# Output bias row moved from an elementwise add on Pool into the output product on TensorE

## The edit

The third bias row is split in three bf16 parts, as the two rows of the first stage are, and each bank of the output product is opened by a bf16 matmul of a matrix of ones with these parts (rows 0, 32 and 64 of a 128-row operand that is zero elsewhere), which puts the bias row on every atom. The four float32 products then accumulate on it. Pool's `add_bias` and its semaphore go; `times_u` signals VectorE directly.

```diff
-        brows = sb("brows", [128, 2, 4, F], bf16)
+        brows = sb("brows", [128, 3, 4, F], bf16)
...
-                                        op=ALU.mult).then_inc(s_xm, 1)
-
-            def add_bias(i, q):
-
-                pool.wait_ge(s_xm, 2 * i + q + 1)
-                nc.gpsimd.tensor_tensor(out=x_nat[:, q, :, :], in0=x_nat[:, q, :, :],
-                                        in1=brow[:, 2, :].unsqueeze(1).to_broadcast((128, TILES, F)),
-                                        op=ALU.add).then_inc(s_xu, 1)
+                                        op=ALU.mult).then_inc(s_xu, 1)
...
                 for q in range(2):
                     normalise(i - 1, q)
-                for q in range(2):
-                    add_bias(i, q)
...
             chained(nc.vector.tensor_tensor(out=brow[:, 2, :], in0=ps[:, 7, 256:384], in1=brow[:, 2, :], op=ALU.add))
+            value = brow[:, 2, :]
+            for a in range(3):
+                chained(nc.vector.tensor_copy(part[:, 0, :], value))
+                nc.vector.tensor_copy(brows[32 * a:32 * a + 1, 2, :, :],
+                                      part[32 * a:32 * a + 1, 0, :].unsqueeze(1).to_broadcast((1, 4, F)))
+                if a < 2:
+                    chained(nc.vector.tensor_tensor(out=rest[:, 0, :], in0=value, in1=part[:, 0, :],
+                                                    op=ALU.subtract))
+                value = rest[:, 0, :]
...
             def output(i, q, h):
                 n = PER * i + 2 * (STEPS - 3) + q
                 pe.wait_ge(s_u, 2 * n + h + 1)
-                for j in range(4):
-                    c = 4 * h + j
-                    last = nc.tensor.matmul(ps[:, 4 * q + 2 + h, j * F:(j + 1) * F], uf[:, q, c * 128:(c + 1) * 128],
-                                            wo[:, :], start=True, stop=True)
-                last.then_inc(s_o, 1)
+                biased(ps[:, 4 * q + 2 + h, :], 2, uf[:, q, h * HALF:(h + 1) * HALF], wo[:, :]).then_inc(s_o, 1)
```

More of the change, by code:

```diff
@@ L212, in gnn_kernel @@
         s_mv = sem("mean_var_ready")
-        s_xm = sem("x_times_u")
         s_xu = sem("x_part_ready")
@@ L516, in _ @@
                         times_u(0, q)
-                    for q in range(2):
-                        add_bias(0, q)
             def pair(i, last=False):
@@ L688, in _ @@
                 chained(nc.vector.tensor_copy(part[:, :, :], value[:, 0:2, :]))
-                nc.vector.tensor_copy(brows[32 * a:32 * a + 1, :, :, :],
+                nc.vector.tensor_copy(brows[32 * a:32 * a + 1, 0:2, :, :],
                                       part[32 * a:32 * a + 1, :, :].unsqueeze(2).to_broadcast((1, 2, 4, F)))
```

## The program it belongs to

```python
xa = ssp(x)
g = rbf @ W_k2f
xi = ssp(xa @ W_i + b_i)
xj = segment_sum(g * ssp(xa @ W_j + b_j)[idx_j], idx_i)
m = xi + xj
for l in range(3):
    y = ssp(m)
    m = m + (ssp(y @ W_res1[l] + b_res1[l]) @ W_res2[l] + b_res2[l])
m = ssp(m)
r = u * x + (m @ W_out + b_out)
out = layernorm(x + r)          # over the 128 features, no scale or shift
```

## Where the time went without the edit

| what | value |
|---|---|
| three timed runs | 2413.06, 2415.85, 2416.81 us; median 2415.85 |
| span of the profiled execution, the only time it has | 2422.8 us |
| busy over the span | PE 84%, PEld 51%, DVE 71%, ACT 83%, POOL 73% |
| busy in 1200 to 1800 us | PE 558.18, PEld 255.89, DVE 474.21, ACT 587.82, POOL 488.50 of 600 us; granted clock 1.00 |
| Pool's add of the bias row, L477 | 98 times, 2380 ns each, 230.9 us busy |
| output products, L1042 | 1568 matmul records, 199.1 us busy |
| the chain that ended last | ACT 36% of the span, PE 19%, issue 7% |
| split of two bias rows in three bf16 parts, DVE L688 to L692 | 22.59 to 25.66 us |

### One profiled run, no edit

The page is one execution under the profiler, slowest core; times in us unless marked ns, Lnnn a source line. Parts: engine busy times, 40 slices in busy tenths (PEclk is TensorE's granted clock), DMA queues, the critical chain, the costliest instruction groups (busy, mean ns, idle before and its releaser), DMA issues.

```text
span 2422.8 us, 40512 instructions
## 1 busy us (share of the span) xinstructions
PE 2031.6 (84%) x9092; PEld 1235.6 (51%) x9187; DVE 1712.8 (71%) x4297; ACT 2011.3 (83%) x3726; POOL 1771.1 (73%) x1931
## 2 busy tenths in 40 slices
PE   2338888888878769999999999999999999999995
PEld 1337778888877634444444444444444444444442
DVE  2236676666766547777777788877777777777885
ACT  1236777777776569999999999999999999999995
POOL 3027777777777648888888788888888888888876
PEclk8679998899998889999999999999999999999998
DMA  9988787777887733333333333333333333333331
GB/s 341 425 333 210 207 215 208 205 196 209 213 210 196 178 110 131 128 128 128 127 138 133 135 139 137 132 139 139 139 139 139 135 130 127 128 126 133 139 130 61
DMA packets 160414, 406.44 MB, mean 168 GB/s; under 512 B 43848, under 2 KB 71246, under 8 KB 155790
## 3 DMA queue, kind: packets, MB, share of 16 engines
q1 hardware_dynamic: 125902, 380.55, 43.6%
q0 software_dynamic: 34496, 25.72, 7.8%
HBM read 238.69 MB, written 167.51 MB: 168 GB/s over the span
## 4 chain that ended last, share of the span: by engine, by line
ACT 36%; PE 19%; issue 7%; DVE 2%; POOL 1%; ACTq 1%; POOLq 0%; DVEq 0%
ACT e L637 19%; ACT t L642 17%; PE ps L1033 8%; PE ps L1042 7%; PE ps L1022 4%; DVE uf L816 1%; ACTq L635 1%; POOL z L506 0%; POOL xj_nat L485 0%; POOL rstd L495 0%; POOL message_sums L459 0%; DVE z L841 0%; DVE stats L850 0%; DVE mv L859 0%; POOLq L76 0%
## 5 line engine op out<-in xcount | busy, mean ns | idle before, releaser
L1033 PE MATMUL ps<-ug,w 128*128 128x512 f32 x2352 | 1160.5, 616 | 96.2 <-DVE ug L816 96.1
L816 DVE SCALAR_TENSOR_TENSOR ug<-t,ps 128x512 f32<-128x512 f32 x1176 | 763.7, 686 | 239.6 <-ACT t L642 220.1
L637 ACT ACTIVATE e<-ps 128x512 f32<-128x512 f32 x1372 | 796.7, 658 | 67.5 <-PE ps L1022 36.6
L642 ACT ACTIVATE t<-e,expb 128x512 f32<-128x512 f32 x1176 | 813.0, 772 | 0.0
L1033 PEld LDWEIGHTS ps<-ug,w 128*128 128x128 f32 x2352 | 393.7, 189 | 793.1 <-DVE ug L816 643.5
L459 POOL DMA_INDIRECT message_sums<-comb,rows x196 | 314.8, 1606 | 196.9 <-issue 139.0
L485 POOL TENSOR_TENSOR xj_nat<-xj_nat,xi_nat 128x1024 f32<-128x1024 f32 x98 | 231.8, 2366 | 255.1 <-DMA xi_nat<-atom_layer_results 249.8
L506 POOL TENSOR_SCALAR z<-z,rstd,shift 128x128 f32<-128x128 f32 x784 | 338.1, 448 | 20.8 <-POOL shift L501 20.8
L567 ACT ACTIVATE e<-ps 128x512 f32<-128x512 f32 x196 | 117.6, 600 | 241.1 <-PE ps L928 174.7
L729 DVE SCALAR_TENSOR_TENSOR z<-t,ps 128x512 f32<-128x512 f32 x196 | 134.5, 686 | 205.7 <-ACT t L574 154.4
L437 POOL DMA_INDIRECT xe<-in_x_dram,dst_now x196 | 194.9, 994 | 87.4 <-issue 44.7
(11 more groups left out here) (96 smaller groups left out, 2232.1 us busy)
## 6 DMA issues: line engine op xcount, KB each, us to landing
x_nat<-in_x_dram SPq DMA_DIRECT2D x196, 512.0 KB
message_sums<-start_rows SPq DMA_DIRECT2D x36, 1408.0 KB
atom_layer_results<-z SPq DMA_DIRECT2D x98, 512.0 KB
xi_nat<-atom_layer_results SPq DMA_DIRECT2D x98, 512.0 KB, 4.5
xj_nat<-message_sums SPq DMA_DIRECT2D x98, 512.0 KB, 3.5
out_dram<-z SPq DMA_DIRECT2D x98, 512.0 KB, 2.6
srow<-in_src_dram SPq DMA_DIRECT2D x48, 256.0 KB
attr<-in_edge_attr_dram SPq DMA_DIRECT2D x48, 128.0 KB
```

The source lines that it names most:

```text
L637: nc.scalar.activation(e[:, q, h * HALF:(h + 1) * HALF], ps[:, lo + h, :], ACT.Exp, **kw).then_inc(s_exp, 1)
L642: nc.scalar.activation(t[:, q, h * HALF:(h + 1) * HALF], e[:, q, h * HALF:(h + 1) * HALF], ACT.Ln, bias=one).then_inc(s_log, 1)
L816: nc.vector.scalar_tensor_tensor(out=target[:, q, half], in0=t[:, q, half], scalar=CAP, in1=ps[:, lo + h, :], op0=ALU.min, op1=ALU.max).th ...
L1033: nc.tensor.matmul(ps[:, lo + h, :], w, ug[:, q, h * HALF:(h + 1) * HALF], start=bool(s % 2), stop=True, skip_group_check=not s % 2).then_ ...
```

## A guess before measuring

ScalarE was taken to bound the atom pairs, waiting for TensorE only at the seam. To about 2416 us, 48 x 0.85 = 41 us, about 2 us of split and under 1 us of last outputs gave 2459 us, 2438 to 2468.

## Timing with the edit

The edit cost 1.5% of the run time.

The kernel after takes 2451.26 us (median of four runs, 2449.11 to 2451.6), the kernel before 2416.33 us with a fourth run beside the three (2413.06 to 2416.86). The ratio is 1.0146, with a 95% interval of 1.0132 to 1.0161: 35 us slower, between 32 and 39.

A forecast was written before the change was run, and what follows sets the result against it.

The forecast's parts named there:

- One product was priced: In TensorE's queue at the seam: one bf16 product of 128x512 takes 379 ns in its record, the next begins 0.22 us after it.
- The four products were to add 0.85 us per pair: At the seam between atom pairs: four bf16 products on TensorE, 0.88 us, make the waiting Exp come about 0.85 us later.
- The rival: At the seam: waits are latency and products fill gaps between weight loads and matmuls; about 2414 us, chance of same 0.05.
- ScalarE was not to make it up in the rest of the pair: Behind the seam: ScalarE is saturated for the rest of the pair and cannot make up the about 0.85 us.
- The cost was placed in the seam alone: Between atom pairs: all four added products per pair stand in the seam; 48 seams x 0.85 = 41 us.
- Taking the add from Pool was to bring nothing: In the pair loop: 2 x 2.38 us per pair leave Pool, which has room (81% busy); VectorE does not wait for it.
- The split was to cost about 2 us at the start: Ahead of TensorE's first product of stage one: eight small VectorE operations for the third row, about 2 us, an estimate.
- the last outputs under 1 us: The last output products: they add under 1 us.
- the seam's term: At the seams between atom pairs: 48 seams x 0.85 = 41 us.

## Looking back

### Why the prediction was right

It forecast 2459 us with a range of 2438 to 2468, and the kernel took 2451.26 us, 1.0146 times the time before (1.0132 to 1.0161). The direction, the place and the mechanism held, and the size was 43 us forecast against 35 us measured.

- **Main cause: four bf16 products per pair stand in TensorE's queue at the seam between two pairs, the one place where ScalarE waits for TensorE.** A pair went from 31.23 to 32.01 us. Put into the kernel before, with Pool's add kept, the products alone cost 34.5 us (ratio 1.0149); with Pool's add gone and no product, the time was that of before (ratio 1.000, 0.999 to 1.001).
- **One product was priced at what TensorE needs from its start to the next one, 0.22 us, not at the 379 ns of its record: right.** At the seam the next matmul begins 0.21 to 0.22 us after it, at a granted clock of 1.00, the 2.4 GHz level. The Trainium skill, TensorE: Matmul & The Clock Gate, section Back-to-back issue gap, gives 1/2.4 ns per column and 2.5 ns for a matmul alone, which for 512 columns is 216 ns, and the trace agrees; the same section's sustained figure of about 131 ns for 512 columns, which it gives for a stream of weight loads and matmuls, is not borne out by these single products between float32 ones, where the spacing is 0.21 us. That a record is longer than the spacing fits the Trainium skill, Perfetto Trace Analysis, section Tensor Engine Instruction (MATMUL, LD_WEIGHTS): a matmul's end is computed from its size and not observed; here 379 ns are recorded where 0.22 us pass.
- **The four products were to add 0.85 us per pair: the right term, a little too large.** It measured 0.78 us. The products add 0.43, 0.21 and 0.21 us, but the first layer of group 0 had 0.07 us in which TensorE waited for VectorE, and that gap closed. I had read the seam as wholly without slack, since the merged rows showed no idle. Over 48 seams this is 37.4 us in place of 41. The rival, that the products would fill gaps and cost nothing, holds for these 0.07 us alone.
- **ScalarE was not to make it up in the rest of the pair: right.** From one waiting Exp to the next its steps follow at 2.18 us before and after. The second stage grew by 37.3 us, and 48 x 0.78 is 37.4.
- **The cost was placed in the seam alone: right, and tested.** With the two products of group 0 issued ahead of the seam, into idle time of TensorE, and the other two left there, the same four products cost 17.6 us (2423.87 against 2406.31 us, ratio 1.0074), with a pair of 31.60 us. The two left in the seam account for 0.36 us of the 0.37 that this pair is longer, so the moved two cost next to nothing.
- **Taking the add from Pool was to bring nothing: right.** Pool's 2 x 2.38 us per pair became waiting for the load of `xi`, and VectorE's softplus took 686 ns with and without it.
- **The split was to cost about 2 us at the start, and the last outputs under 1 us: neither shows in the time.** TensorE does wait 2.2 us longer for VectorE ahead of its first product of stage one (3.10 us in place of 0.87, rows below). But soon it waits some 20 us for a load of the atoms, and behind that wait it is only 0.2 us later than before: the split is hidden there. The end of the kernel, from the start of the last softplus on, took 25.9 us in both.

TensorE at the start, before:

```profile
34.86 1.97 PE L940 MATMUL ps<-ident,x_nat 128*128 128x128 f32 x8 [0.87 <-DVE flag L716]
...
64.01 1.12 PE L940 MATMUL ps<-ident,x_nat 128*128 128x128 f32 x4 [21.27 <-DMA x_nat<-in_x_dram]
```

and after:

```profile
37.57 1.97 PE L937 MATMUL ps<-ident,x_nat 128*128 128x128 f32 x8 [3.10 <-DVE flag L713]
...
64.21 1.12 PE L937 MATMUL ps<-ident,x_nat 128*128 128x128 f32 x4 [19.95 <-DMA x_nat<-in_x_dram]
```

So of the 8 us between forecast and outcome some 3.5 are the seam's term and 2 to 3 the split and the last outputs. The rest stays open: the medians differ by 34.9 us and the seams account for 37.3 us. The interval of the ratio reaches from 32 to 39 us and holds both. The first stage varies by more than that: in the profiled executions the second stage began at 867.4 us before and 856.7 us after, and in three kernels profiled on one chip at 844.4 us without the split and at 848.1 and 848.7 us with it.

### What to carry to other kernels

An engine that is busy 98% of a stage can still wait for another one at one spot per iteration, and what is added at that spot costs nearly its full length, iteration after iteration: here 0.78 us x 48. Work that moves from an engine with room to one that others wait for is best issued where that one idles; two of these products, issued before the seam in TensorE's idle time, cost next to nothing (a pair of 31.60 us with the other two left in the seam). What the moved work frees is worth looking up in the waits first: Pool already waited for a load in this loop, 172.8 us of 1100, and without the add it waited 353.5 us.

### What the runs showed of the hardware that was not expected

A bf16 product of 128 columns in a stream of float32 products costs more than a quarter of one of 512 columns: about 0.11 us against 0.21 us, with 0.05 us to the next start and the rest as a longer run of the products behind it (0.95 against 0.89 us for eight records). Cutting the columns to a quarter saved half of the cost, not three quarters: the kernel with narrow products took 1.0075 times the time before, the one with wide products 1.0146.
